# Dense-layer products of a recommender kernel: four in every second slot instead of two in every slot

## The diff under test

The 28 products are issued four to a slot in slots 17, 19, 21, 23, 1, 3 and 5 in place of two to a slot in slots 17 to 23 and 0 to 6. Their order and operands stay. The wait for the second part of the loaded features stays ahead of product 8, in slot 21.

```diff
-DNN_SLOT, PER_SLOT = 17, 2
+DNN_SLOT, PER_SLOT, DNN_STEP = 17, 4, 2
...
                 for k in range(PRODUCTS // PER_SLOT):
-                    at = DNN_SLOT + k
+                    at = DNN_SLOT + DNN_STEP * k
                     i, there = turn(it, s, at % UNITS, ahead=1 - at // UNITS)
```

## The program it belongs to

```python
logit = relu(X @ lin_W + lin_b)                      # X: 16384 x 39
emb = emb_tables[arange(26), sparse_idx]             # 16384 x 26 x 64, gathered
att = emb
for l in range(3):                                   # 2 heads of 32
    q, k, v = (split_heads(att @ W[l]) for W in (Wq, Wk, Wv))
    out = merge_heads(softmax(q @ k.T) @ v)
    att = relu(out + att @ Wres[l])
dnn_in = concat([X[:, 26:], emb.reshape(B, 26 * 64)])    # 13 + 1664 features
h = relu(dnn_in @ dnn_W1 + dnn_b1)                   # 256 wide: the products of the change
h = relu(h @ dnn_W2 + dnn_b2)                        # 128 wide
return sigmoid(logit + concat([att.reshape(B, 26 * 64), h]) @ out_W)
```

## Where the time went without the edit

| | |
|---|---|
| median of 3 runs | 9071.03 us |
| profiled execution, its own time | 9070.68 us |
| its span | 9068.9 us |
| TensorE busy (granted clock) | 7694.8 us, 85% (0.944) |
| VectorE, ScalarE, GpSimd busy | 5070.8, 4197.5, 3205.2 us |
| mean busy share of the 16 DMA engines | about 0.4, 108 GB/s |
| chain that ended last | TensorE 75%, issue 7%, ScalarE 6%, DMA 4% (k_bd from qk_sb 3%) |
| d_ps products L416 | 3328, 960.6 us busy, 408 ns of one |
| TensorE idle before the scores L382 until the k_bd transfer | 137.0 us, 186 times |

### Profiler output for the unedited kernel

How to read it: one execution, slowest core, us unless ns; L and a number is a source line. 1 busy time by engine, 2 the same in 40 slices (tenths; PEclk the granted TensorE clock), 3 DMA queues, 4 the chain that set the end, 5 groups by cost and what they waited for, 6 DMA issues and landing times.

```text
span 9068.9 us, 407058 instructions
## 1 busy us (share of the span) xinstructions
PE 7694.8 (85%) x175360; PEld 4974.0 (55%) x175360; DVE 5070.8 (56%) x9416; ACT 4197.5 (46%) x7427; POOL 3205.2 (35%) x3401
## 2 busy tenths in 40 slices
PE   5888888888888888888888888888888888888888
PEld 3555555555555555555555555555555555555555
DVE  4555555555555555555555555555555555555555
ACT  3444444444444444444444444444444444444444
POOL 6243342433423324334243242332433424334230
PEclk9999999999999999999999999999999999999999
DMA  4444444444445445445454444444444444444454
GB/s 99 103 113 106 110 114 103 112 106 109 113 100 115 108 105 116 104 107 113 103 114 112 105 113 101 112 110 106 113 106 112 111 105 113 106 109 112 102 115 91
DMA packets 741693, 981.23 MB, mean 108 GB/s; under 512 B 173610, under 2 KB 588599, under 8 KB 740151
## 3 DMA queue, kind: packets, MB, share of 16 engines
q1 hardware_dynamic: 412470, 737.70, 34.6%
q0 software_dynamic: 106496, 109.26, 5.9%
q10 hardware_dynamic: 221184, 109.08, 5.8%
HBM read 116.47 MB, written 0.07 MB: 13 GB/s over the span
## 4 chain that ended last, share of the span: by engine, by line
PE 75%; issue 7%; ACT 6%; DMA 4%; ACTq 4%; SPq 3%; POOL 1%; DVE 0%; POOLq 0%; DVEq 0%
PE qk_ps L315 14%; PE o_ps L368 13%; PE s_ps L382 12%; PE o_ps L345 11%; PE d_ps L416 8%; PE v_ps L333 8%; PE t_ps L355 3%; DMA k_bd<-qk_sb 3%; ACTq L494 3%; PE t_ps L396 3%; SPq L220 3%; ACT x L537 2%; ACT by_field L481 2%; ACT x L482 1%; ACT qk_sb L462 1%
## 5 line engine op out<-in xcount | busy, mean ns | idle before, releaser
L288 POOL DMA_INDIRECT rows<-in_table,idx_now x3328 | 3182.6, 956 | 1057.6 <-issue 990.4
L567 DVE TENSOR_REDUCE row_max<-s_ps 128x16 f32<-128x416 f32 x1536 | 908.7, 592 | 3686.3 <-PE s_ps L382 3629.9
L315 PE MATMUL qk_ps<-x,w_k 64*64 64x416 f32 x6144 | 1522.1, 571 | 1224.9 <-ACT x L537 938.7
L368 PEld LDWEIGHTS o_ps<-pt_bd,v_sb 128*32 128x32 f32 x49152 | 1138.5, 112 | 1124.5 <-issue 878.7
L462 ACT ACTIVATE qk_sb<-qk_ps 128x832 f32<-128x832 f32 x1536 | 1324.4, 862 | 683.0 <-PE qk_ps L318 625.6
L279 POOL TENSOR_TENSOR idx_now<-idx_in,offs_sb 128x52 int32<-128x52 int32 x64 | 21.1, 330 | 4540.6 <-DMA idx_in<-in_idx 4537.8
L455 ACT ACTIVATE e_sb<-e_sb 128x416 f32<-128x416 f32 x1536 | 848.1, 552 | 1513.9 <-DVE e_sb L569 1500.9
L318 PE MATMUL qk_ps<-x,w_q 64*64 64x416 f32 x6144 | 1529.7, 575 | 0.0
L368 PE MATMUL o_ps<-pt_bd,v_sb 128*32 128x104 f32 x49152 | 1501.3, 261 | 21.7 <-DMA pt_bd<-pt_sb 9.7
L333 PEld LDWEIGHTS v_ps<-w_v,x 64*64 64x64 f32 x49152 | 1150.8, 146 | 637.8 <-issue 631.4
L345 PE MATMUL o_ps<-x,w_r 64*64 64x416 f32 x6144 | 1488.8, 562 | 1.4 <-ACT x L537 1.0
(11 more groups left out here) (44 smaller groups left out, 3683.3 us busy)
## 6 DMA issues: line engine op xcount, KB each, us to landing
pt_bd<-pt_sb SPq DMA_DIRECT2D x3072, 128.0 KB
k_bd<-qk_sb SPq DMA_DIRECT2D x3072, 104.0 KB
x_dnn<-by_field ACTq DMA_DIRECT2D x256, 256.0 KB
rows<-in_table,idx_now POOLq DMA_INDIRECT x3328
x_dnn<-by_field ACTq DMA_DIRECT2D x256, 160.0 KB
x_all<-in_xt SPq DMA_DIRECT2D x64, 39.0 KB
idx_in<-in_idx SPq DMA_DIRECT2D x65, 26.0 KB, 3.1
w_emb<-in_w SPq DMA_DIRECT2D x2, 832.0 KB
```

Source lines behind the costliest of these rows:

```text
L288: pool.indirect_dma_start(out=rows[:, f, half], out_offset=None, in_=table, in_offset=bass.IndirectOffsetOnAxis(ap=idx_now[:, 2 * f + e:2 ...
L315: pe.matmul(qk_ps[halves[1 - e], 1, 0:COLS], w_k[half, l, :], src[half, c, :, 0:FIELDS], start=True, stop=True)
L368: last = pe.matmul(o_ps[quads[b], 0, g * QCOLS:(g + 1) * QCOLS], v_sb[u % VSLOTS][:, e, g, HD * h:HD * h + HD], pt_bd[u // 2 % 2][:, :, u ...
```

## Expected

TensorE was taken to bound the kernel where the change acts. Waits of 3.7 us less 0.9 us returned gave 2.8 us times 64, or 179 us, over about 9065 us: 9250 us predicted, range 9120 to 9370 us.

## Measured

Slower: a run takes 2.5% more time than it did.

With four products in every second slot the kernel takes 9311.77 us (median of 4, from 9278.0 to 9332.93) against 9081.63 us for the kernel before on the same chips: a ratio of 1.0246, 95% interval 1.0204 to 1.0288. It is slower, by about 230 us, or 3.6 us in each of the 64 iterations. The profiled execution took 9314.9 us.

The account below looks back on a forecast made before the run.

Parts of the forecast that it names:

- the work of TensorE is neutral: On TensorE, moving two products from an even to an odd slot: 3.78 plus 5.52 us replaces two times 4.65.
- the loss is cover taken from the key transfer: Even slots, where keys are issued, get 0.87 us shorter, leaving about 4.5 us before the odd slot's scores.
- the wait in each slot: Lost cover in odd slots: 0.87 us each in 21 and 23, 0.6 in 19 and 7, 0.4 in 3 and 5.
- the part that returns: A longer pair of slots relieves the probabilities' transfers, so 0.9 us is taken off the 3.7 us.
- The other side: Keys land in 4.5 us once traffic is spread, so time stays at about 9065 us; chance of same 0.10.

## Afterwards

### Why the prediction was right, and which of its terms were off

The forecast was 9250 us, from 9120 to 9370; the kernel took 9311.77 us.

**Right: the work of TensorE is neutral.** The prediction had a slot with two products at 4.65 us, one without at 3.78 us, and so the same sum for a pair of slots however four products are shared between them. The short slots measured 3.78 us (3.59 in slots 18, 20 and 22), and with the gaps ahead of the scores and of the attention outputs taken off, slots 17 to 8 of an iteration took 80.43 us before and 80.70 us after.

**Right: the loss is cover taken from the key transfer, and this is the main cause.** The keys of a pair of units are issued in an even slot, and the scores of the odd slot behind are the first to need them. The even slot lost its two products, 0.87 us, and the products that went to the odd slot stand behind the scores, where they cover nothing. TensorE's gap ahead of the scores went from 0.67 to 3.74 us in slots 17 to 8 of an iteration, 3.07 us times 64 or 196 us of about 230. The matmuls' wait for k_bd in the whole trace went from 53.1 to 250.3 us. Three runs bear it out: with the blocks of four kept but put in the even slots the kernel took 1.0022 of the time before; with the changed order kept and half the bytes of the keys left out it took 9141.59 us in one execution; and with the changed order kept and two key transfers issued in place of four, it took 8920.61 us, 0.9827 of the time before, with the gap at 0.01 us. Where the products stand matters too: put ahead of the scores in the same odd slots, they gave back a third of the loss (9229.73 us), in slots 3, 5 and 19, and not in slot 7, which has none. A rival, that blocks of four starve the short slot between them, falls as the main cause, but it has a part in slot 7: with two key transfers in place of four no scores waited there, and yet the slot took 4.37 us in place of 3.78, as the next slot's projections waited 0.71 us for ScalarE. So about 0.6 us an iteration, or 38 us, of the 196 would by that kernel be lost there even with the keys on time.

**Off: the wait in each slot.** The prediction took a full 0.87 us each in slots 21 and 23, since there the keys already came last, 0.6 us in 19 and in 7, and 0.4 us each in 3 and 5: 3.7 us. Measured, the gaps grew by 0.20 and 0.40 us in slots 21 and 23, 0.74 in 19, 1.03 in 7, 0.08 in 3 and 0.63 in 5: 3.08 us. The full 0.87 us for slots 21 and 23 came from reading slot 23 off one iteration: its scores waited 0.18 us there, but over the iterations the mean gap there was 0.05 us and in slot 21 0.02 us, so cover was still to spare in most of them. Slot 7 was the opposite: in the kernel before its scores began 5.78 us after the issue with a mean gap of 0.03 us, and the change left 0.87 us less. The reason given for slot 7, that ScalarE gets its exponentials later, is real but hidden behind the keys: in the change its gap was the keys' and slot 8 waited for nothing, and only with the keys out of the way did ScalarE's lateness show, as the 0.71 us above.

**Off: the part that returns.** 0.9 us was taken off because a longer pair of slots would relieve the probabilities' transfers and through them the keys. There was little to return: the gap ahead of the attention outputs was 0.17 us before and is gone. And less traffic of the probabilities did nothing for the keys: with the probabilities' bytes halved, the wait before the scores stayed at 244.7 us against 250.3. So 3.7 less 0.9 should have been 3.1 less 0.2. That 2.8 us came out next to 2.9 is luck, two errors that cancel. Between the two profiles an iteration grew by 3.8 us: these 2.9, 0.3 in the rest of slots 17 to 8, and 0.6 in slots 9 to 16, which took 59.17 us before and 59.80 after. Those slots have no products before or after, and three other kernels that move the same bytes with other orders of the products took 58.86, 58.88 and 59.36 us there. Whether the change adds to them or the profiled executions scatter by as much stays open; it is about 40 us of the 244 between the two profiles. The clock isn't the reason: in slots 9 to 16 it was granted at 0.868 before and 0.864 after, and in slots 17 to 8 at 1.00 in both.

**The other side, that the keys land within the 4.5 us left,** was nearly so in slot 21 (4.67 us) and slot 3 (4.69 us), where the waits are small, and not in slots 5, 7 and 19 (5.32 to 5.74 us). The time needed from issue to scores belongs to the slot more than to the cover: 5.78 us before and 5.74 us after in slot 7, 5.73 and 5.70 us in slot 19. It is the transfer itself that lasts longer: after the change the last packet of the keys ended 5.25 us after the first issue in slot 7 and 4.10 us in slot 21 (5.19 and 4.55 before). Why it does was not settled.

The Trainium skill, DMA: Bandwidth & Descriptors, section "Anatomy of one DMA — SWDGE (gpsimd) path", puts one transfer issued by GpSimd at a fixed 2.0 us plus its bytes at 436 GB/s; the keys are issued by SyncE, so what follows carries the figure over. For four transfers of 104 KB whose issues follow each other by the measured 0.65 us (four in 2.60 us), that is an estimate of 1.95 + 2.0 + 0.24, or about 4.2 us. The trace has 4.7 to 5.7 us from issue to scores, more than the estimate, and with it alone one would have called the change neutral. By the same page half the bytes would save 0.12 us; 0.31 to 0.59 us were measured. For two transfers in place of four the same estimate is 1.3 us less, all of it time of issuing, and the order agrees with the runs: taking out two of four transfers did more than halving the bytes of all four (a gap of 0.01 us against 1.84).

### What to carry to other kernels

Filler work on the bottleneck engine is not only work: where it stands decides which transfer it covers. Before moving it, list for each transfer in flight the issue, the first reader and the work between, for every kind of slot and as a mean over iterations; filler behind the reader covers nothing, and filler moved to help one transfer takes cover from the next in the ring, as the run with the blocks in the even slots did (keys 53.1 to 24.3 us, probabilities 9.7 to 78.5 us). Where a buffer is filled by several transfers issued one after the other, try fewer issues before fewer bytes: here two transfers of 104 KB were in sooner than four of 52 KB. (The two also write only half of the partitions; no run separates that from the number of issues.)

### What the runs showed of the hardware

- Four transfers of 104 KB, SBUF to SBUF, issued in 2.60 us or more, let the first matmul that reads them start 4.67 to 5.74 us after the first issue; two of them, issued in 1.30 us or more, were there within 4.18 us in slot 19. From the first issue to the keys' last packet it took 4.10 to 5.25 us with four and 2.6 to 3.7 us with two (means of a slot).
- Halving the 128 KB probability transfers left the keys' wait as it was (244.7 against 250.3 us), though they are issued right behind the keys, but slots 9 to 16 took 58.05 us with them in place of 59.80, and 57.81 us with two key transfers in place of four. Halving the keys' bytes gave 59.04 us, within what the runs scatter there. The clock granted there was 0.885, 0.875 and 0.864 in the kernels with 58.05, 57.81 and 59.80 us. Whether less traffic or the clock came first was not looked into.
- The granted clock of TensorE was 0.944 before, 0.942 after and 0.948 in the fastest run. Nearly all of what is missing from 1 fell in slots 9 to 16: there it was 0.855 to 0.885 in the eight kernels, in slots 17 to 8 it was 0.998 or more. Waits of about 1 us ahead of the scores were not followed by slower matmuls: the scores took 0.92 us behind a wait of 1.05 us and 0.90 to 0.92 us without one.
